# Splitting the residual of the last two output rounds into two single-pass parts on GpSimd

**Profile.** One profiled execution on the slowest core, in us unless ns is written; L12 is line 12 of the kernel. 1 busy time (PEld: TensorE's weight loads), 2 busy tenths in 40 slices (PEclk: granted clock), 3 DMA queues, 4 the chain that ended last, 5 costly groups with the idle time before them and its releaser, 6 DMA issues.

```text
span 440.6 us, 5699 instructions
## 1 busy us (share of the span) xinstructions
PE 413.8 (94%) x2082; PEld 330.5 (75%) x2082; DVE 330.7 (75%) x704; ACT 294.6 (67%) x536; POOL 20.8 (5%) x30
## 2 busy tenths in 40 slices
PE   8999999997999999999999999999289999899893
PEld 8998999975787788989888888888276655344662
DVE  4577777767778778686866887787848886688975
ACT  1466666677767767676766557655459987793476
POOL 2820000000000000000000000000000000000600
PEclk9999999999999999999999999999779999999998
DMA  8220200008000000000000000000000000000045
GB/s 317 103 97 1 97 2 0 1 16 366 0 0 2 1 0 1 0 1 0 1 1 0 2 0 0 1 0 2 0 0 0 3 0 1 0 0 0 2 167 214
DMA packets 5642, 15.44 MB, mean 35 GB/s; under 512 B 752, under 2 KB 752, under 8 KB 5232
## 3 DMA queue, kind: packets, MB, share of 16 engines
q1 hardware_dynamic: 5472, 14.83, 8.9%
q10 hardware_dynamic: 144, 0.26, 0.2%
HBM read 10.90 MB, written 4.19 MB: 34 GB/s over the span
## 4 chain that ended last, share of the span: by engine, by line
PE 77%; DVE 12%; ACT 9%; issue 1%; DMA 1%; ACTq 0%; DVEq 0%
PE bank L349 16%; PE bank L350 16%; PE bank L353 16%; PE bank L357 10%; PE bank L521 6%; PE bank L475 6%; PE bank L460 3%; PE bank L441 2%; ACT x L692 1%; PE bank L507 1%; PE bank L537 1%; DVE cell L764 1%; DVE lnst L1005 1%; DVE hT L769 1%; ACT gi L549 1%; ACT gg L564 1%
## 5 line engine op out<-in xcount | busy, mean ns | idle before, releaser
L349 PE MATMUL bank<-h_hi,lw_lo 128*128 128x512 f32 (+1 forms) x182 | 71.2, 391 | 3.2 <-ACT go L549 3.0
L350 PE MATMUL bank<-h_hi,lw_hi 128*128 128x512 f32 (+1 forms) x182 | 70.6, 388 | 0.0
L353 PE MATMUL bank<-h_lo,lw_hi 128*128 128x512 f32 (+1 forms) x182 | 70.6, 388 | 0.0
L606 ACT ACTIVATE gg<-cell 128x512 f32<-128x512 f32 (+1 forms) x50 | 30.7, 613 | 47.8 <-DVE cell L836 35.5
L549 ACT ACTIVATE gi<-bank,lbias 128x512 f32<-128x512 f32 (+1 forms) x66 | 44.1, 668 | 7.9 <-PE bank L353 6.3
L350 PE MATMUL bank<-hs_hi,lw_hi 128*128 128x512 f32 (+1 forms) x128 | 48.9, 382 | 0.0
L349 PE MATMUL bank<-hs_hi,lw_lo 128*128 128x512 f32 (+1 forms) x128 | 48.9, 382 | 0.0
L353 PE MATMUL bank<-hs_lo,lw_hi 128*128 128x512 f32 (+1 forms) x128 | 48.7, 380 | 0.0
L549 ACT ACTIVATE go<-bank,lbias 128x512 f32<-128x512 f32 (+1 forms) x66 | 44.5, 674 | 0.0
L549 ACT ACTIVATE gg<-bank,lbias 128x512 f32<-128x512 f32 (+1 forms) x66 | 44.3, 671 | 0.0
L349 PEld LDWEIGHTS bank<-h_hi,lw_lo 128*128 128x128 f32 x182 | 34.2, 188 | 12.1 <-ACT go L549 3.2
(11 more groups left out here) (121 smaller groups left out, 755.3 us busy)
## 6 DMA issues: line engine op xcount, KB each, us to landing
x_res<-xs_dram SPq DMA_DIRECT2D x2, 2048.0 KB, 9.4
out_dram<-x SPq DMA_DIRECT2D x16, 256.0 KB, 2.0
xt_in<-xT_dram SPq DMA_DIRECT2D x15, 256.0 KB, 3.6
lw_raw<-lw_dram SPq DMA_DIRECT2D x1, 1536.0 KB, 8.5
mats<-mats_dram SPq DMA_DIRECT2D x1, 384.0 KB, 5.0
xt_in<-xT_dram ACTq DMA_DIRECT2D x1, 256.0 KB, 3.8
mats<-mats_dram SPq DMA_DIRECT2D x1, 256.0 KB, 3.6
lw_raw<-lw_dram SPq DMA_DIRECT2D x1, 256.0 KB, 5.2
```

The costliest lines, as they stand in the source:

```text
L349: nc.tensor.matmul(out, lw_lo[:, wk, cols], hi, start=start, stop=False)
L350: nc.tensor.matmul(out, lw_hi[:, wk, cols], hi, start=False, stop=False)
L353: return nc.tensor.matmul(out, lw_hi[:, wk, cols], lo, start=False, stop=stop)
L606: nc.scalar.activation(gg[:, s, 0:n], cell[:, s, 0:n], ACT.Tanh).then_inc(w.tanh_ready, 1)
```

**Timings so far.**

- median of 3 runs: 442.4 us (441.5 to 443.03)
- the profiled execution's own time: 442.41 us
- its span in the profile: 440.6 us
- TensorE (PE) busy over the span: 413.8 us, 94%
- VectorE (DVE) busy: 330.7 us, 75%
- ScalarE (ACT) busy: 294.6 us, 67%
- GpSimd (POOL) busy: 20.8 us, 5%
- granted TensorE clock, mean: 0.984

**Reference program.**

```python
# x [64, 128, 128] (batch, node, channel), adj [128, 128]
h = relu(einsum('ts,bsh->bth', adj, x @ Wg0 + bg0))
h = relu(einsum('ts,bsh->bth', adj, h @ Wg1 + bg1))
for p in 1..4:                      # windows of p nodes: last state of an LSTM
    last = lstm_last(Wih[p-1], Whh[p-1], ..., windows(h, p))
    h[:, last node of each window] = last
x = layernorm(x + h)                # this is x1
# second part, on x1
agg = einsum('nm,bmd->bnd', A_hat, x1)
h   = relu(batchnorm(agg @ W1.T + b1, g1, be1))      # 256 channels
out = batchnorm(h @ W2.T + b2, g2, be2)              # 128 channels
return layernorm(x1 + out)
```

**Change tried.**

`x1` of groups 8 to 15 (rounds 2 and 3) is split by GpSimd into `x1_hi`, its value in the type float32r, and `x1_lo`, the rest. A copy of the identity matrix is made in the same type. In the last stage the identity product of these eight groups, one float32 matmul, becomes two float32r matmuls into the same bank. GpSimd starts on it when the last round of `x1` is normalised. The new tiles lie where the LSTM weights and gates were.

```diff
+        x1_hi = at("x1_hi", 144, [P, G // 2, NT], F32R)
+        x1_lo = at("x1_lo", 160, [P, G // 2, NT], F32R)
+        ident_r = at("ident_r", 176, [P, P], F32R)
...
@@ block.gpsimd, after centre and before the wait for bn_ready
+            for q in range(Q):
+                pool.wait_ge(*x1_ready(ITERS - 1, q))
+            nc.gpsimd.tensor_copy(ident_r[:, :], ident[:, :]).then_inc(ident_r_ready, 1)
+            for c in range(G // 2):
+                own = x1[:, batches(G // 2 + c), :].rearrange("p b d -> p (b d)")
+                nc.gpsimd.tensor_copy(x1_hi[:, c, :], own).then_inc(x1_hi_ready, 1)
+                pool.wait_ge(x1_hi_ready, c + 1)
+                nc.gpsimd.tensor_tensor(x1_lo[:, c, :], own, x1_hi[:, c, :].bitcast(F32),
+                                        ALU.subtract).then_inc(x1_split, 1)
...
@@ block.tensor, last stage
+            def add_x1_parts(r, q):
+                c = (r - 2) * Q + q
+                pe.wait_ge(x1_split, c + 1)
+                nc.tensor.matmul(sum_bank(r, q)[:, :], ident_r[:, :], x1_hi[:, c, :], start=True, stop=False)
+                nc.tensor.matmul(sum_bank(r, q)[:, :], ident_r[:, :], x1_lo[:, c, :], start=False, stop=False)
+
             pe.wait_ge(centre_step, 2)
+            pe.wait_ge(ident_r_ready, 1)
             for r in range(ITERS):
                 for q in range(Q):
                     if r >= 2:
                         pe.wait_ge(*normalised(r - 2, q))
-                        add_x1(r, q)
+                        add_x1_parts(r, q)
```

More of the change, by code:

```diff
@@ L206, in build @@
         w2_read, st2_done = sem("w2_read"), sem("st2_done")
-        centre_step = sem("centre_step")
+        centre_step, ident_r_ready = sem("centre_step"), sem("ident_r_ready")
+        x1_hi_ready, x1_split = sem("x1_hi_ready"), sem("x1_split")
         bn2_dve, bn2_act, bn2_pool, sum_done = sem("bn2_dve"), sem("bn2_act"), sem("bn2_pool"), sem("sum_done")
```

**Forecast.** TensorE was taken to bound the last stage up to the root of round 2, then ScalarE's scaling; four groups at 0.39 us less end it 1.6 us earlier, with 0.2 us at most for GpSimd: 440.8 us, range 439.8 to 442.2 us.

**Outcome.** The edit cost 0.86% of the run time.

The changed kernel takes 445.84 us (median of 6 runs, 445.25 to 447.19) beside 442.14 us of the kernel before (median of 6, 441.02 to 443.03): 3.7 us more, a ratio of 1.0086 with a 95% interval of 1.0069 to 1.0104. It became slower. The profiled execution took 445.31 us with a span of 443.1 us; that of before took 442.41 us with a span of 440.6 us.

A forecast was written before the change was run, and what follows sets the result against it.

The forecast's parts named there:

- the last stage: Last stage: two float32r passes, 0.47 us, replace 0.86 us; root of round 2 and the end come 1.6 us earlier.
- the rest goes into slack: Round 3 of the last stage: 0.39 us saved per group, another 1.6 us, gains nothing since ScalarE is full.
- the size and the place of GpSimd's work: After x1 is complete: eight casts of 0.61 us and eight subtractions of 1.28 us, about 15 us, from 366 to 382 us.
- this work costs nothing beyond 0.2 us: Batch norm statistics: GpSimd's split costs only if it slows VectorE or ScalarE there, 0.2 us at most in the likeliest case.
- the other side: GpSimd traffic stretches VectorE's statistics and the W2 pass by a tenth over 15 us: up to 3 us, 443.8 us; slower 0.09.

**Why the prediction was wrong.**

**The main cause.** The kernel went from 442.14 to 445.84 us because GpSimd's split ran at the same time as the factors of the first batch norm. These are nine VectorE instructions on 128x2 and 128x1 values, nearly all waiting for the one before, with nothing else for TensorE and ScalarE to do meanwhile. Those that read two tensors from SBUF (the on-chip memory) with a GpSimd instruction in progress, and one `tensor_scalar` that reads and writes SBUF, were over only when that instruction was: a subtraction takes 1.27 us and a cast 0.61 us, and 0.16 us became 1.23 and 0.52 us. The chain went from 1.81 to 4.99 us, and behind the idle time TensorE had half its clock for a few microseconds, 1.70 us more. With the split moved behind the factors, and nothing else changed, the kernel took 441.14 us, 4.7 us less, and the chain 1.81 us.

**Right: the last stage.** The prediction put two float32r passes at 0.47 us in place of 0.86 us, said that only the four groups of round 2 count and that the rest goes into slack, and came to a gain of 1.6 us. With the old product put back beside the same split the time was 447.47 us instead of 445.84 us, 1.6 us; by the traces the last stage went from 19.87 to 18.10 us, 1.77 us. TensorE saved 8 x 0.4 = 3.2 us there, and half of it went into slack as forecast: ScalarE's idle time ahead of the root of round 2 was 2.50 us and is 0.90 us, and from there on ScalarE's own scaling fills the time.

**Right: the size and the place of GpSimd's work.** Forecast were 15 us, from 366 to 382 us; it was 10.1 + 4.9 us, from 364.2 to 379.7 us.

**Wrong: that this work costs nothing beyond 0.2 us.** This is the step that failed. With the split made but the old identity products kept, the kernel took 447.47 us beside 442.26 us of the kernel before in the same series of runs, 5.2 us more, where at most 0.2 us was allowed. The prediction looked for GpSimd's price in its length and its slack, and at the wide VectorE instructions near it. Those were not touched: `bn_stats` on 128x512 took 693 ns before and after, also with GpSimd at work. It didn't look at the stretch from 374 to 378 us, where the path runs through instructions of 0.16 us in series. There it is not the share of VectorE's time that counts, but how many of its instructions wait, each for the rest of one long GpSimd instruction.

**Wrong: the form of the other side.** Slower was given one chance in eleven, with 443.8 us, by wide instructions slowed by a tenth over 15 us, reckoned at up to 3 us (a tenth of 15 us is 1.5 us). What happened was neither a tenth nor the wide ones: 0.16 us became 1.23 us. With GpSimd's instructions cut in halves in the same place, the longest of the chain fell to 0.57 us and the chain to 2.71 us (one execution, read from its trace), so it is a wait for the end of an instruction and not a share of a bandwidth.

**Not in the prediction: the clock.** TensorE's idle time ahead of the W2 products went from 1.80 to 4.98 us, and the granted clock was at 0.50 from about 381.2 to 384.6 us: 3.4 us at half clock cost 1.7 us. With small products of zeros in the gap the clock stayed at 1.00, the W2 products took 27.75 instead of 29.45 us, and the kernel took 443.78 us, 2.1 us less, though the chain of factors was as long as ever (5.01 us).

**The sign was in the trace of before.** GpSimd splits the LSTM weights in the same manner at the start of the kernel, and the timeline of VectorE and GpSimd there (start us, length us, engine, line, operation, tiles) shows the same waits:

```profile
9.53 1.27 POOL L324 TENSOR_TENSOR lw_lo<-lw_raw,lw_hi 128x512 fp32r<-128x512 f32 x1
...
10.29 0.52 DVE L716 SCALAR_TENSOR_TENSOR dsm<-dsm 128x1 f32<-128x1 f32 x1
10.85 0.16 DVE L718 TENSOR_TENSOR dsm<-dsm 128x1 f32<-128x1 f32 x1
...
13.22 1.27 POOL L324 TENSOR_TENSOR lw_lo<-lw_raw,lw_hi 128x512 fp32r<-128x512 f32 x1
13.29 0.35 DVE L749 SCALAR_TENSOR_TENSOR ahatT<-ahatT,dsm,bank 128x128 f32<-128x128 f32 x1 [1.51 <-PE bank L387]
13.56 0.96 DVE L752 TENSOR_TENSOR lbias<-vecs 128x16 f32<-128x16 f32 x1
```

A 128x1 instruction takes 0.52 us and ends at 10.81 us, with GpSimd's at 10.80 us, and the next, with GpSimd idle, takes 0.16 us; one on 128x16, both inputs in SBUF, takes 0.96 us and ends at 14.52 us, GpSimd's at 14.49 us. The one at 13.29 us, whose second tensor lies in PSUM, is over in 0.35 us. Whoever sets a load of 16 such GpSimd instructions beside a serial chain can read its price from these rows.

The Trainium skill, "SBUF — State Buffer", section "Who interferes with whom", states it as a rule: a VectorE instruction with two SBUF inputs contends with a GpSimd instruction that reads SBUF, one in a two-port mode contends with GpSimd too, and the engine that issues first holds the shared ports for its whole instruction while the other is blocked. By that rule, the traces agree where they can tell. Two SBUF inputs took 1.23 us instead of 0.16 us. With one SBUF input (reciprocal, 0.17 us; `bn_stats`, 0.69 us) or an input in PSUM (0.75 us) the time was that without GpSimd. And with GpSimd's instructions in halves, a VectorE instruction with two SBUF inputs that started 0.04 us ahead of GpSimd's took its usual 0.16 us. The `tensor_scalar` has one SBUF input and was held up, and its mode isn't visible in the trace.

**What stays open.** The pieces explain +3.1 us, the medians differ by 3.7 us. Six executions of the changed kernel had mean granted clocks of 0.984 (445.25 and 445.31 us) and 0.976 to 0.977 (445.63 to 447.19 us), and only one of 0.984 left a trace, so in the others the stretch at half clock may have been longer. That wasn't shown, but in the traced execution with the old identity products beside the split it was longer, from about 377.2 to 384 us, and the W2 products took 29.69 us. Executions also differ ahead of the change: the factors began at 375.51 us in the kernel before, at 374.91 us in the changed one and at 373.89 us with GpSimd's instructions in halves, with granted clocks of 0.74, 0.80 and 0.89 at 320 to 328 us. So the single 439.87 us of the last is no measure of what halving is worth. And the kernel with the split moved behind the factors gained 1.1 us by the medians (442.26 to 441.14 us), where its last stage was 1.84 us shorter.

**What to carry to other kernels.**

GpSimd with time to spare is not free help: ask which VectorE instructions its own will meet, and whether these stand in series on the path. Wide instructions that read PSUM or a single tensor went on untouched here, while tiny ones in series, those with two SBUF inputs and a `tensor_scalar` with one, paid up to nearly one whole GpSimd instruction each; so place the GpSimd work beside the first kind (one more wait made 445.84 us into 441.14 us). Cutting its instructions in two shortened the chain from 4.99 to 2.71 us, in one execution. And where a path is stretched in front of TensorE, add what the clock costs when the idle time grows.

**What the runs showed of the hardware.**

The granted clock at an idle time of TensorE, ahead of the same products of this kernel: with 1.80 us of idle time (the kernel before) and with 2.69 us (GpSimd's instructions in halves, one execution) it stayed at 1.00. With 4.98 us (the changed kernel) it was at 0.50 for about 3.4 us, from shortly after TensorE had started again, and the 27.75 us of W2 products became 29.45 us. With 4.94 us (the split with the old identity products) it fell some 2 us into the idle time and was back at 1.00 at 384 us. So where the fall comes differs from one execution to the next, and the one of 2.69 us doesn't show that such an idle time is always free. Eighteen products of zeros (36 passes) in the gap were enough to keep the clock at 1.00. The Trainium skill, "TensorE: Matmul & The Clock Gate", Part 1, says that the gate is set by how busy TensorE has been recently; these windows agree with it. A float32r pass of 512 columns cost 0.23 us in the middle of float32 products as it does in the LSTM stage, and the change of type between them showed no cost: 0.23 + 0.23 + 0.89 us a group.
